# A key-value summation kernel: a second lead tile, another order of the start, and more tiles in split form

**Profile.** How to read it: one execution, slowest core, us unless ns; L and a number is a source line. 1 busy time by engine, 2 the same in 40 slices (tenths; PEclk the granted TensorE clock), 3 DMA queues, 4 the chain that set the end, 5 groups by cost and what they waited for, 6 DMA issues and landing times.

```text
span 192.8 us, 2988 instructions
## 1 busy us (share of the span) xinstructions
PE 183.8 (95%) x862; PEld 131.6 (68%) x862; DVE 163.8 (85%) x460; ACT 149.4 (77%) x384; POOL 126.6 (66%) x129
## 2 busy tenths in 40 slices
PE   7999699989999999999999999999999999998884
PEld 2555455758767787687777887778777787585443
DVE  2799869999999999899899999999999999632461
ACT  3466658889899898998999989999899798227131
POOL 1322924997959779869698897988979989200000
PEclk9999979999999999999999999999999999998899
DMA  6599401001001001010020100000000000000000
GB/s 184 186 367 344 124 3 56 0 0 54 2 0 54 5 2 54 0 54 3 0 54 0 23 35 3 0 0 0 0 3 0 3 0 0 0 3 0 0 0 10
DMA packets 5905, 7.85 MB, mean 41 GB/s; under 512 B 497, under 2 KB 3449, under 8 KB 5889
## 3 DMA queue, kind: packets, MB, share of 16 engines
q1 hardware_dynamic: 5376, 6.26, 10.7%
q0 software_dynamic: 144, 0.85, 1.2%
q10 hardware_dynamic: 368, 0.56, 0.9%
HBM read 7.63 MB, written 0.03 MB: 40 GB/s over the span
## 4 chain that ended last, share of the span: by engine, by line
PE 73%; DVE 14%; ACT 4%; POOL 3%; DMA 2%; issue 2%; SPq 0%; POOLq 0%; ACTq 0%; DVEq 0%
PE ps L946 10%; PE ps L948 9%; PE ps L947 9%; PE ps L983 7%; PE ps L975 7%; PE ps L974 7%; PE ps L970 5%; PE ps L959 4%; PE ps L918 4%; DVE n L691 4%; DVE kn L707 3%; DMA ctx_s<-in_ctx 2%; PE ps L989 2%; DVE bn L657 1%; POOL z_lo L398 1%
## 5 line engine op out<-in xcount | busy, mean ns | idle before, releaser
L406 POOL TENSOR_TENSOR kn_lo<-kn,kn_hi 128x1024 fp32r<-128x1024 f32 (+1 forms) x43 | 90.0, 2097 | 16.4 <-ACT kn_hi L514 16.4
L691 DVE TENSOR_REDUCE n<-k_sq 128x8 f32<-128x512 f32 x98 | 63.3, 680 | 5.5 <-ACT k_sq L530 4.6
L707 DVE SCALAR_TENSOR_TENSOR kn<-rinv,ps 128x512 f32<-128x512 f32 x98 | 66.3, 677 | 1.6
L530 ACT ACTIVATE k_sq<-ps 128x512 f32<-128x512 f32 x98 | 54.6, 593 | 3.8 <-PE ps L948 2.3
L514 ACT ACTIVATE kn_hi<-kn 128x512 fp32r<-128x512 f32 x74 | 46.4, 633 | 1.2
L946 PE MATMUL ps<-wk_lo,zT_hi 128*128 128x512 f32 x96 | 41.7, 434 | 0.4 <-DVE kn L707 0.3
L948 PE MATMUL ps<-wk_hi,zT_hi 128*128 128x512 f32 x96 | 38.2, 398 | 0.0
L947 PE MATMUL ps<-wk_hi,zT_lo 128*128 128x512 f32 x96 | 38.1, 397 | 0.0
L974 PE MATMUL ps<-kn_hi,z_lo 128*128 128x512 f32 x74 | 33.8, 457 | 0.0
L975 PE MATMUL ps<-kn_hi,z_hi 128*128 128x512 f32 x74 | 29.2, 394 | 0.0
L535 ACT ACTIVATE nrm<-n 128x8 f32<-128x8 f32 x98 | 20.5, 209 | 9.9 <-DVE n L691 9.8
(11 more groups left out here) (163 smaller groups left out, 194.8 us busy)
## 6 DMA issues: line engine op xcount, KB each, us to landing
ctx_s<-in_ctx SPq DMA_DIRECT2D x12, 256.0 KB, 2.8
row<-in_rows POOLq DMA_DIRECT2D x1, 832.0 KB, 8.0
wk_s<-in_wk ACTq DMA_DIRECT2D x2, 256.0 KB, 3.7
wq_s<-in_wq SPq DMA_DIRECT2D x1, 512.0 KB, 3.7
w_s<-in_w SPq DMA_DIRECT2D x2, 256.0 KB, 4.0
fc_q<-in_fc SPq DMA_DIRECT2D x2, 256.0 KB, 4.9
wv_s<-in_wv SPq DMA_DIRECT2D x1, 512.0 KB, 5.7
wo_s<-in_wo SPq DMA_DIRECT2D x1, 512.0 KB
```

The source lines that it names most:

```text
L406: nc.gpsimd.tensor_tensor(kn_lo[:, buf, at:INNER], kn[:, buf, at:INNER], kn_hi[:, buf, at:INNER].bitcast(F32), ALU.subtract).then_inc(kn_l ...
L530: nc.scalar.activation(k_sq[:, buf, half * HALF:(half + 1) * HALF], k_ps[buf][:, half, :], ACT.Square).then_inc(sq_ready, 1)
L691: nc.vector.tensor_reduce(n2[:, buf, half * HH:(half + 1) * HH], heads(k_sq[:, sq, :])[:, half * HH:(half + 1) * HH, :], AX_X, ALU.add).th ...
L707: nc.vector.scalar_tensor_tensor(heads(kn[:, buf, :])[:, h, :], rinv[:, buf, h].unsqueeze(2).broadcast_to([P, HH, XD]), 1.0 / TINY, k_ps[k ...
```

**Timings so far.**

| | before |
|---|---|
| median of 3 runs | 193.63 us (192.49 to 197.81) |
| profiled execution | 194.71 us, span 192.8 us |
| PE busy | 183.8 us, 95% |
| DVE busy | 163.8 us, 85% |
| ACT busy | 149.4 us, 77% |
| POOL busy | 126.6 us, 66% |
| chain that ended last | PE 73%, DVE 14%, ACT 4%, POOL 3%, DMA 2% |

**Computes.**

```python
def _L0_xattn_ref(Q, K, V, wq, wk, wv, wo, bo, w1, b1, w2, b2, ln1_g, ln1_b, ln2_g, ln2_b):
    Qn = _layernorm(Q, ln1_g, ln1_b)
    Kn = _layernorm(K, ln1_g, ln1_b)      # K = V = ctx_1024, 6272 x 128
    Vn = _layernorm(V, ln1_g, ln1_b)
    q, k, v = ...                         # 16 heads of 64
    qn = _l2norm(q)
    kn = _l2norm(k)
    attn = jnp.einsum('bhqd,bhkd->bhqk', qn, kn)
    out = jnp.einsum('bhqk,bhkd->bhqd', attn, v)
    ...
    x = Q + out @ wo + bo
    xn = _layernorm(x, ln2_g, ln2_b)
    h = jax.nn.gelu(xn @ w1 + b1, approximate=False)
    return x + h @ w2 + b2
```

**Change tried.** Tiles 0 and 1 are both in the lead slot, loaded and normalised together; the folded key weights go to the other key buffer; TensorE makes tile 1's first keys ahead of the transposes of tiles 2 to 4. GpSimd makes the shifts of groups 0 and 1, two z tiles of group 1 and both splits before its loop; its weight preparation (`weight_extra`) moves from tiles 1 to 7 to the end of the loop, and the loads it needs go to the end of the load queue. The split form begins at tile 3 instead of 5, and tiles with place 1 below 36 are wholly split where their lower half was exact. `xq` moves from VectorE to GpSimd, and the query's work begins some tiles earlier. The standard deviation of group 2 is taken one tile earlier. Some clock-keeping products are removed in the head and some added in the tail.

```diff
-X_AT, Q_AT, QT_AT, V_AT = 6, 12, 16, 20
+X_AT, Q_AT, QT_AT, V_AT = 1, 8, 12, 16
-BRIDGE = 4
-FIRST_SPLIT = 1 + GROUP
+FIRST_SPLIT = 3
+HALF_FROM = TILES - 13
...
-            return (group_of(s) % RING, place_of(s)) if s else (LEAD, 0)
+            return (group_of(s) % RING, place_of(s)) if s > 1 else (LEAD, s)
...
         def split_from(s):
-            return 0 if place_of(s) != 1 and s <= WHOLE_UNTIL else HALF
+            return HALF if s > WHOLE_UNTIL or (place_of(s) == 1 and s >= HALF_FROM) else 0
...
@@ sync
-            sp.dma_start(ctx_s[:, LEAD, 0:1, :], ctx_v[:, 0:1, :]).then_inc(ctx_in[LEAD], 16)
-            for g in range(2):
-                sp.dma_start(ctx_s[:, g, :, :], ctx_v[:, 1 + GROUP * g:1 + GROUP * (g + 1), :]).then_inc(ctx_in[g], 16)
+            sp.dma_start(ctx_s[:, LEAD, 0:2, :], ctx_v[:, 0:2, :]).then_inc(ctx_in[LEAD], 16)
+            sp.dma_start(ctx_s[:, 0, 1:GROUP, :], ctx_v[:, 2:1 + GROUP, :]).then_inc(ctx_in[0], 16)
+            sp.dma_start(ctx_s[:, 1, :, :], ctx_v[:, 1 + GROUP:1 + 2 * GROUP, :]).then_inc(ctx_in[1], 16)
...
@@ gpsimd
-            first_z(LEAD, range(1), -1)
-            first_z(0, range(GROUP), 0)
-            pool.dma_start(row[:, :], rows.partition_broadcast(P)).then_inc(in_row, 16)
-            pool.wait_ge(one_zero_ready, 2)
+            first_z(LEAD, range(2), -1)
+            pool.wait_ge(one_zero_ready, 2)
+            z_shift(0, first=1)
+            first_z(0, range(1, GROUP), 0)
+            z_shift(1)
+            first_z(1, range(2), 1)
+            z_split(1)
+            z_split(0, first=FIRST_SPLIT - 1)
...
-            early_weights = {1: (0,), 2: (1,), 3: (2, 3), 4: (4,), 5: (5,), 6: (6,), 7: (7,)}
-            for s in range(1, TILES):
+            for s in range(2, TILES):
                 group, place = group_of(s), place_of(s)
-                if s == 1:
-                    z_shift(1)
-                    weight_extra(0)
-                    continue
+                if place == 2 and 0 < group < GROUPS - 2:
+                    z_shift(group + 2)
+                if s == X_AT + 3:
+                    pool.wait_ge(x_stat, 3)
+                    nc.gpsimd.tensor_scalar(xq[:, :], xs[:, :], x_mv[:, 0:1], x_r[:, 1:2],
+                                            ALU.subtract, ALU.mult).then_inc(xq_ready, 1)
                 if s == 4:
                     z_shift(2)
-                if place == 2 and 0 < group < GROUPS - 2:
-                    z_shift(group + 2)
                 if is_split(s - 1):
                     kn_low(s - 1)
-                if s == 2 or (place == 0 and 0 < group < GROUPS - 1):
+                if place == 0 and 0 < group < GROUPS - 1:
                     z_split(group + 1)
-                for j in early_weights.get(s, ()):
-                    weight_extra(j)
                 if s >= LATE:
                     residual_extra(s - LATE)
+            for j in (4, 5, 6, 7, 0, 1, 2, 3):
+                weight_extra(j)
...
@@ scalar
+            group_std(LEAD, -1, end=2)
+            weight_high(0)
             zT_high(2, 1, end=1)
-            zT_high(0, 2, end=1, bank=7)
-            square(0, 0)
+            group_std(0, 0, first=1)
+            weight_high(1)
+            zT_high(2, 2, first=1, end=2, bank=7)
+            square_half(0, 0, 0)
+            square_half(0, 0, 1)
+            norm(0, 0, 0)
             zT_high(0, 3, first=1)
-            norm(0, 0, 0)
             norm(0, 0, 1)
...
-                if s == 4:
-                    group_std(2, GROUP, 2)
                 square(s, s % 2)
...
+                if s == 3:
+                    group_std(2, 2)
...
@@ vector (start; loop)
-            stats(LEAD, range(1))
+            stats(LEAD, range(2))
...
             stats(1, range(0, 2))
             head_sums(0, 0, 0, 0)
+            stats(1, range(2, GROUP))
             head_sums(0, 0, 0, 1)
+            inverse(0, 0, 0)
+            normalise(0, 0, 0, 0)
             zT_low(0, 3, first=1)
-            inverse(0, 0, 0)
             inverse(0, 0, 1)
-            normalise(0, 0, 0, 0)
             normalise(0, 0, 0, 1)
-            stats(1, range(2, GROUP))
...
-                    dve.wait_ge(x_stat, 3)
-                    nc.vector.tensor_scalar(xq[:, :], xs[:, :], x_mv[:, 0:1], x_r[:, 1:2],
-                                            ALU.subtract, ALU.mult).then_inc(xq_ready, 1)
...
@@ tensor
             transposes(LEAD, 1, end=1)
-            keep_clock(0, BRIDGE)
+            transposes(LEAD, 2, first=1, end=2, bank=7)
             first_keys(0)
-            transposes(0, 2, end=1, bank=7)
             first_keys(1)
+            keys(1, halves=(0,), set_no=2)
             transposes(0, 1 + GROUP, first=1)
+            keys(1, halves=(1,))
+            keep_clock(0, 2)
...
-            for s in range(1, TILES):
+            for s in range(2, TILES):
...
-                if s == 1:
-                    keep_clock(0, 3)
...
             hidden_bias(0)
-            keep_clock(4, 3)
+            keep_clock(4, 4)
             hat_transpose(0, 5)
+            keep_clock(4, 1)
...
             hat_transpose(1, 6)
+            keep_clock(4, 1)
...
             hat_transpose(2, 6)
+            keep_clock(4, 1)
```

More of the change, by code:

```diff
@@ L322, in whole_count, with z_split_count @@
             return sum(is_split(t) and split_from(t) == 0 for t in range(s + 1))
+        def z_split_count(group):
+            return 1 if group == 1 else 2 if group == 0 else group + 1
         block = ctx.enter_context(nc.Block())
@@ L344, in _ @@
             load(2)
+            sp.dma_start(wq_s[:, :], wq).then_inc(in_wq, 16)
             sp.dma_start(sel[:, :], chunk_select).then_inc(in_tail_w, 16)
@@ L351, in _ @@
                 sp.dma_start(attn_w[:, n, :], w).then_inc(in_tail_w, 16)
+            sp.dma_start(w1_s[:, :], w1).then_inc(in_pool_w, 16)
+            sp.dma_start(fc1_q[:, :], fc1).then_inc(in_pool_w, 16)
+            sp.dma_start(fc2_q[:, :, :], fc2.rearrange("(c p) n -> p c n", c=MC)).then_inc(in_pool_w, 16)
+            sp.dma_start(row[:, :], rows.partition_broadcast(P)).then_inc(in_row, 16)
             for group in range(RING, GROUPS):
@@ L376, in first_z, with z_shift @@
                                             ln_c[:, slot, j:j + 1], ALU.mult, ALU.add).then_inc(z_ready, 1)
-            first_z(LEAD, range(1), -1)
-            first_z(0, range(GROUP), 0)
-            pool.dma_start(row[:, :], rows.partition_broadcast(P)).then_inc(in_row, 16)
-            pool.wait_ge(one_zero_ready, 2)
-            def z_shift(group):
+            def z_shift(group, first=0):
                 slot = group % RING
                 pool.wait_ge(r_ready, group + 2)
-                nc.gpsimd.tensor_tensor(ln_mr[:, slot, :], mv[:, slot, :, 0], ln_r[:, slot, :],
+                nc.gpsimd.tensor_tensor(ln_mr[:, slot, first:GROUP], mv[:, slot, first:GROUP, 0], ln_r[:, slot, first:GROUP],
@@ L387, in z_shift @@
                                         ALU.mult).then_inc(mr_ready, 1)
                 pool.wait_ge(mr_ready, group + 2)
-                nc.gpsimd.tensor_tensor(ln_c[:, slot, :], one_zero[:, 0:1].broadcast_to([P, GROUP]), ln_mr[:, slot, :],
-                                        ALU.subtract).then_inc(zc_ready, 1)
-            def z_split(group):
+                nc.gpsimd.tensor_tensor(ln_c[:, slot, first:GROUP], one_zero[:, 0:1].broadcast_to([P, GROUP - first]),
+                                        ln_mr[:, slot, first:GROUP], ALU.subtract).then_inc(zc_ready, 1)
@@ L393, in z_split @@
+            def z_split(group, first=0):
                 slot = group % RING
                 pool.wait_ge(z_ready, 1 + GROUP * (group + 1))
-                nc.gpsimd.tensor_scalar(z_hi[:, slot, :, :], z[:, slot, :, :], 1.0, 0.0, ALU.mult,
+                nc.gpsimd.tensor_scalar(z_hi[:, slot, first:GROUP, :], z[:, slot, first:GROUP, :], 1.0, 0.0, ALU.mult,
                                         ALU.add).then_inc(z_hi_ready, 1)
-                pool.wait_ge(z_hi_ready, group)
-                nc.gpsimd.tensor_tensor(z_lo[:, slot, :, :], z[:, slot, :, :], z_hi[:, slot, :, :].bitcast(F32),
-                                        ALU.subtract).then_inc(z_lo_ready, 1)
+                pool.wait_ge(z_hi_ready, z_split_count(group))
+                nc.gpsimd.tensor_tensor(z_lo[:, slot, first:GROUP, :], z[:, slot, first:GROUP, :],
+                                        z_hi[:, slot, first:GROUP, :].bitcast(F32), ALU.subtract).then_inc(z_lo_ready, 1)
@@ L429, in weight_extra @@
                 elif j == 4:
+                    pool.wait_ge(in_small, 16)
                     nc.gpsimd.memset(decay[:, 0:1], 1.0).then_inc(decay_step, 1)
@@ L491, in _, with group_std @@
             act.dma_start(xs[:, :], x).then_inc(in_x, 16)
-            def group_std(slot, count, group):
+            def group_std(slot, group, first=0, end=GROUP):
                 act.wait_ge(var_ready, group + 2)
```

(116 more changed lines are left out.)

10 lines of the change are left out of this document (2 added, 8 removed).

**Effect.** The edit saved 2.9% of the run time.

| | before | after |
|---|---|---|
| median | 194.44 us (192.49 to 197.81, 4 runs) | 188.06 us (187.90 to 188.56, 4 runs) |
| profiled execution | 194.71 us, span 192.8 us | 188.56 us, span 186.4 us |
| PE busy | 183.8 us | 179.1 us |
| DVE busy | 163.8 us | 161.6 us |
| ACT busy | 149.4 us | 152.1 us |

The ratio, taken without executions more than 1.5% above the fastest of their kernel (here 197.81 us), is 0.9709, with a 95% interval of 0.9619 to 0.9798: faster. The interval is wide because of the kernel before, whose executions spread over 5 us; those of after lie within 0.7 us.

The account below looks back on a forecast made before the run. The prediction took TensorE to bound the kernel past the start, closely followed by VectorE, ScalarE and GpSimd. Its terms, 3 + 0.8 + 0.3 + 0.4 = 4.5 us, took 193.6 us to 189.1 us, range 186.3 to 193.0 us.

Parts of the forecast that it names:

- TensorE bounds the loop: Past the start: TensorE bounds the kernel, busy for all 20 us in 120 to 140 us, closely followed by three other engines.
- The wait for the split of group 1 goes: At the start: with GpSimd's split ahead of the weight work, group 1's transposes no longer wait 1.58 us for z_lo.
- The lowered clock behind that wait: At the start: exact product took 2.96 us against 1.88 later; 1.5 us gained if idle time lowered the clock.
- VectorE limits the head, so tile 1 brings 0.5 us: At the start: VectorE is full, 5.00 of 5 us in 15 to 20 us, so an earlier tile 1 brings about 0.5 us.
- Taking xq off VectorE: In the query's work: moving xq to GpSimd takes a 1.42 us piece out of the chain, partly slack; 0.8 us gained.
- Eight wholly split tiles: Place-1 tiles in the loop: TensorE saves 1.3 us in all, but nearly full ScalarE and GpSimd get more work; 0.3 us gained.
- My strongest way to no gain: In the loop: loaded ScalarE and GpSimd delay every fourth tile about 0.5 us, taking back 4 us; with clock drops, 194 us.
- The tail's products: In the tail: added clock-keeping products may speed the product over w2, 1.90 us against 1.03 later; 0.4 of 0.87 us gained.
- The head's 3 us: At the start: wait, clock and earlier tile 1 together, held to 3 us since VectorE cannot run ahead of its own work.

**Why the prediction was right, and where its steps missed.**

The prediction was 189.1 us, in a range of 186.3 to 193.0 us, and faster; measured were 188.06 us, against 194.44 us for the kernel before beside it. Direction and range held. The terms behind them did so only in part: one had the wrong cause, and three were too small.

**Main cause.** TensorE bounds the kernel, and the change takes time off TensorE: waits, and products. At full clock the kernel before takes about 193.1 us (five executions, 192.40 to 193.20) and the kernel after 188.05 us (188.00 and 188.11): 5.0 us. The parts of it, each changed by itself: the z of group 1 made in time, so that TensorE does not wait 1.58 us for its split, 1.5 us (the kernel before with only that changed took 191.6 us); the query's work earlier and xq off VectorE, 1.4 us (the kernel after with that put back took 189.4 us); eight place-1 tiles wholly split, 0.8 us (the kernel after with that put back took 188.8 us; by the spans it is 1.0 to 1.1 us). These sum to 3.7 us.

The rest, 1.3 us, no run assigns. Moving the weight work behind the loop, alone and from the kernel before, took 1.3 us off at full clock (191.8 us), but part of that is the same time as xq's: GpSimd's kn_lo beside xq began 0.8 us earlier there than in the kernel before with its 1.58 us wait filled with products of zeros and the weight work in place (39.24 against 40.04 us), and xq took 1.11 instead of 1.64 us. Apart from that, the traces show about 0.7 us at the start: tile 3's first key product began at 16.56 to 16.98 us in four kernels with one lead tile, and at 16.00 to 16.01 us in three with two lead tiles; only the profiled execution of after itself had 16.59 us, and there the lead tiles' data came late (first statistics at 5.52 us, against 4.79 to 4.95 us). Two exact tiles turned into split ones should bring some 0.7 us (1.72 us of exact products, from the first start to where the next product could start, against six of 0.23 us, twice), an estimate from the traces' starts.

The parts need not add up exactly: with z in time and xq still on VectorE, the wait for xq grew to 2.18 us in one trace. The remaining 1.4 us of the 6.4 us between the medians are clock.

**TensorE bounds the loop: right.** It was busy for all of 100 to 140 us before and after.

**The wait for the split of group 1 goes: right in size, wrong in cause.** The prediction said that the weight work held up the split. The runs showed otherwise: with the weight work alone moved behind the loop, the wait was 1.58 us as before; with only the z of group 1 made by GpSimd and ScalarE together at tile 1 and split at once, it was gone, and tile 5 began at 23.50 us, against 25.58 us where the wait was only filled with products of zeros (both at full clock) and 26.80 us before. The split had waited for ScalarE, which made the second pair of z tiles at 18.70 to 19.57 us. The row to look at was that of the split itself, whose 0.39 us of idle time before it named ScalarE.

**The lowered clock behind that wait, 1.5 us, if the idle time brought it down: the cause stays open.** The products after the wait ran slower in the trace of before (2.96 us against 1.88 us), and tile 5 began 1.2 and 1.5 us later than in two variants that kept the clock. The first of those filled the wait with products of zeros, but the second (the weight work alone moved) had the whole 1.58 us wait and still had 1.00 in 20 to 30 us. Nor did the size last: of the 1.2 us ahead of before that the filled wait had at tile 5, 0.7 us was left from tile 10 on, as the wait for xq grew from 0.88 to 1.38 us. Clock drops differ between executions of one kernel: of 32 executions of the kernel before only five had a mean clock of 1.000. The Trainium skill, in "TensorE: Matmul & The Clock Gate", Part 1, says that the window over which the gate watches TensorE is free-running, and that the number of slow products at the start of one kernel differs between runs for that reason. That the clock differs between runs, the 32 executions bear out (192.4 to 198.0 us); the dips in the traces here came later, from 20 us on.

**VectorE limits the head, so tile 1 brings 0.5 us: about right, as far as traces tell.** No run changed this alone. Tile 3 began at the same time in the traces of before and after, and about 0.7 us earlier in the three variants of after than in the four kernels with one lead tile.

**Taking xq off VectorE, 0.8 us: mis-sized, 1.4 us, together with the query's earlier place, which no run parts from it.** The prediction took xq for a piece of 1.42 us of work, part of which the tiles behind could absorb. Most of its length is no work but a hold. In the kernel before it started at 41.75 us while GpSimd ran kn_lo, and ended at 43.16 us, 0.08 us after kn_lo:

```profile
40.70 2.38 POOL L406 TENSOR_TENSOR kn_lo<-kn,kn_hi 128x1024 fp32r<-128x1024 f32 x1
...
41.75 1.41 DVE L772 TENSOR_SCALAR xq<-xs,x_mv,x_r 64x128 f32<-64x128 f32 x1
...
43.22 0.14 PEld L1011 LDWEIGHTS ps<-cst_col,xq 64*128 64x128 f32 x1 [1.31 <-DVE xq L772]
```

In five traces it took 1.10, 1.11, 1.41, 1.64 and 1.64 us, and each time it ended less than 0.1 us after the kn_lo that ran beside it. So this operation of VectorE was held until the operation of GpSimd beside it was over. Not every one is: the reciprocal of x_r, started 0.2 us before inside the same kn_lo, took 0.15 us. How long xq takes on VectorE when nothing holds it no run shows; on GpSimd, in after, it took 0.80 us. The Trainium skill, in "SBUF — State Buffer", section "Who interferes with whom", describes such a lock: VectorE and GpSimd share a pair of ports, tensor_scalar (xq's operation) can run in a mode that takes both pairs, and whichever of the two engines issues first then keeps the shared pair for its whole instruction. The five ends of xq agree; which mode xq ran in no trace shows.

**Eight wholly split tiles, 0.3 us: mis-sized, 0.8 us.** I set 1.0 us aside for ScalarE and GpSimd, which were nearly full. They became fuller, 19.73 us each of 20, and still did not hold TensorE up: its only waits behind tile 4 were three for a split or a conversion, 0.07, 0.13 and 0.38 us. My strongest way to no gain, that they would take back 4 us, did not occur.

**The tail's products, 0.4 us: mis-sized, 1.2 us in the traces.** In the trace pair the product over w2 fell from 1.90 to 1.03 us and the tail shortened by 1.2 us. But a pair of traces is one execution each. With these products taken back out of the kernel after, one of five executions kept the clock, at 187.93 us, and the others took 190.27 to 192.01 us; with them, all 12 executions of the kernel after and of two variants had 0.998 or more. The median was 190.63 us without and 188.06 us with them, not timed side by side. Where those four executions lost their clock no trace shows, as the profiled one was at 1.000. But the tail of before and of its three variants had a dip to 0.66 to 0.68 in every trace, and in the one that had no other dip (193.23 us against 191.8 us at full clock) it cost 1.4 us.

That the sum came so near is in part luck. Its 4.5 us held some clock (the 1.5 us behind the wait, before it was cut down, and the 0.4 us of the tail), and the work it counted was well under the 5.0 us measured at full clock. The head's 3 us, cut down from 3.6 us by a limit to which no row gave a size, stood against 3.4 us at tile 5 in the traces, but its main cause was another; the other three terms came to 1.5 us, against 1.4, 0.8 and 1.2 us.

**What to carry to other kernels.**

Read the idle time of the releaser too: the engine that released a wait may itself have been waiting, and then an order changed on it does nothing for that wait (1.58 us stayed 1.58 us with the weight work moved away). A gain in the head has to survive the next fixed point: with the z of group 1 made in time, 3.3 us were won at tile 5 and 0.6 us were left at the end of that trace, as a wait for xq grew to 2.18 us and the clock fell after it. Where executions of one kernel spread, list the granted clock of each and compare at equal clock; products of zeros placed where the engine waits anyway cost next to nothing here (187.93 us without, 188.00 us with them, both at full clock) and with them the spread was gone (12 of 12 executions at 0.998 or more, against one of five without).

**What was not expected of the hardware.**

- A VectorE operation of 64x128 elements took 1.10 to 1.64 us according to when GpSimd's 2.4 us operation beside it ended (less than 0.1 us before it, in five traces). Its length in a row is mostly a wait in disguise, with no idle time in brackets to give it away.
- GpSimd's and ScalarE's busy time of 19.73 us in 20 did not delay TensorE in that stretch at all, and in the whole loop behind tile 4 by no more than 0.38 us at a time. Full engines beside the one that bounds were no loss here.
- The same 1.58 us wait in TensorE's work came with a granted clock of 0.83 in 20 to 30 us in one trace (the kernel before) and of 1.00 in another (the same kernel with GpSimd's weight work moved). One profile is one draw.
